# A four-layer kernel on one core: deeper, unrolled pipelining around two attentions, one transpose for the row maxima, and GpSimd adding the heads to the residual

## The chip, the cores and the metric

The kernel runs on 1 core of one Trainium2 chip. The metric is the device time in microseconds (us) of one execution. TensorE (PE; PEld is its weight load), VectorE (DVE), ScalarE (ACT), GpSimd (POOL) and SyncE (SP, which issues the DMAs here) run their own instruction streams and meet at semaphores.

## What is computed

A token array x of 8 sequences, 256 tokens and 128 features (float32) passes four residual layers, each on the layer norm of x:

```python
x = x + L0_attn(ln(x))   # causal linear attention, 16 heads of 8: running sums of k v^T and k, num / max(den, eps)
x = x + L0_ffn(ln(x))    # 8 experts: top 2 gates, then each expert takes the 128 best tokens of each sequence; gelu
x = x + L1_attn(ln(x))   # causal softmax attention, 16 heads of 64, low-rank keys and values
x = x + L1_ffn(ln(x))    # shared SwiGLU + 8 routed experts, top 2 within the better of two groups
```

In the kernel each head's query and output weights are folded with the key and value weights (A and N), so that scores are x A x^T and values are x N.

## The kernel before, in words

Tokens lie on partitions, 128 at a time: 16 chunks, 2 to a sequence. x stays in SBUF (X). Float32 products that need precision are made as three matmuls of a high and a low part (mm3, lines 258 to 262). The work has five stretches, and within each every engine has its own order of stages, written out by hand; semaphores say when a stage may begin.

**First attention** (lines 638 to 694 on DVE, 1071 on PE, 340 on POOL, 438 on ACT). Per chunk: DVE normalises (L646), PE transposes (L1027), ACT copies, PE projects to q, k, v (L1036), ACT makes exponentials, DVE makes the features (L655), POOL multiplies keys by values into 1152 columns (key_values, L328), PE sums them over the tokens with a causal matrix (states, L1054 and L1056; the carry from the first chunk of a sequence is L1066), DVE multiplies by the queries out of PSUM (L661), sums groups of 8 into num and den in SBUF (L668), guards and inverts den (L673, L675), multiplies num by it (L679, both operands in SBUF), PE transposes and projects (L1019, L1044), DVE adds to X (L686) and takes statistics (L601). The function tiles runs the stages over the chunks with a lag of 0 to 4 chunks for each stage, three blocks peeled and a hardware loop (Fori) between. POOL also cuts the low parts of the last layer's weights (cut_low, L336), and after the stretch subtracts a column from two weight arrays (L345 to L349).

**Gates and expert selection** (about 127 to 186 us). After a normalisation with logits, DVE computes the gates (L727 to L744) and 16 rounds of max and replace (L750, L751) on 64 rows, which end with L752 and L753. Beside that PE builds A and N: keys_values(0 to 3) (L1106, four blocks each, 128 rows contracted), then eight pairs of multiplied(i) (L1117, 64 rows contracted) and hidden0(i + 2) (L1096, 128 rows), ACT copying each out (made_high, gelu) and POOL cutting low parts (L356). When the last hidden0 is done POOL builds the bias array b2b (L363). spread(0) (L1149) on PE waits for L753 and for b2b, and starts the first sequence's expert layer.

**Second attention** (lines 1172 to 1264 on PE). 64 steps, one for each pair of heads of each sequence, all written out (a_steps). In step i PE runs in this order: project(i+2) (queries, 6 matmuls of 256 columns), slot, scores_t(i) (transposed scores, 6 matmuls), scores(i+1), attend(i-1) (6 matmuls in float32, 12 in the trace, L1247), turn_max(i+1) (four transposes of one column of row maxima, L1215), values(i+2) (3 matmuls of 512 columns). DVE runs low_queries (L794), slot, row_max (L805, L806), add_heads, layers. add_heads inverts the softmax sums (L816) and adds the two heads' outputs to X in four operations of 128 columns (L822). ACT copies the queries (L505), runs slot, the exponentials (L514), copies the row maxima as one row of 512 columns into q_hi (maxima, L523) and keeps the values (L533). POOL zeroes the non-causal halves (L379). A slot is a piece of a neighbouring layer in PSUM bank 7, by r = i mod 8: at r = 7 spread, at r = 0 outputs0 (the first expert layer of the next sequence, L1157 with 128 rows and L1158 with the 64 rows of self32 and b2b), at r = 4 its transposes, at r = 2 and 3 the transposes and gate logits of the sequence just finished. The layer norm of the finished sequence runs on DVE in layers: moments at r = 0 and 2 (L622 to L627), application at r = 1 and 3 (L633), with a power on POOL between. values(i) uses bank 7 too and waits for the slot's readers (lines 1259 to 1262).

**The end of the second attention.** In steps 60 to 63 DVE computes the second layer's gates for the sequences 0 to 6 (gate_part(0, ...), six parts of 2 to 7 small operations, L909 to L941). PE then runs hidden(0), attend(64), hidden(1), and the transposes and logits of the last sequence (lines 1309 to 1319) before outputs(0).

**Last layer.** For each sequence PE runs outputs(b) (the experts, L1331, and the shared half, L1339) and hidden(b+2); DVE weighs the experts' outputs by the gates (L972), gates the hidden activations (L874, L882, L886) and adds to X; POOL adds the eight experts (L396, L398, L402). After ffn(0, 0) DVE does all six parts of the gates of sequence 7 (lines 998 and 999); then a Fori loop runs two sequences at a time.

## Time and profile before

| | us |
|---|---|
| median of 3 runs | 643.58 (641.8 to 645.92) |
| the profiled execution | 642.98 |
| its span, first to last instruction | 641.3 |
| PE busy | 564.3 (88%) |
| DVE busy | 435.6 (68%) |
| ACT busy | 245.5 (38%) |
| POOL busy | 174.8 (27%) |

The profiled execution has 1.68 us outside its span. The mean granted TensorE clock is 0.931 of 2.4 GHz; a stretch shows either 1.0 (2.4 GHz) or 0.5 (1.2 GHz) or a mix over time. "x4" is a count of instructions; a float32 matmul shows as two. Busy times of PE include modelled ends.

### The profile page before, as it was taken

Reading aid. Unit: us, or ns where it says so; the run is one execution under the profiler, and the core shown is the slowest. Engines: PE = TensorE matmul, PEld = TensorE weight load, DVE = VectorE, ACT = ScalarE, POOL = GpSimd, SP = SyncE. Lnnn points to the kernel's source line nnn. Section 1 sums busy time; section 2 is a strip of 40 time slices with the busy share of each in tenths; the row PEclk is TensorE's granted clock in tenths of the full one; section 3 lists DMA queues with packets and bytes.
Section 4 is the critical chain, followed back from the end, with each engine's and each line's share of the span. In section 5 each row is a group of like instructions: output and inputs, shape, how many; then the busy total and the mean of one; then the engine's idle time right before and its main releaser. Section 6 shows DMA issues by size and latency. Waiting matters only on the chain.

```text
span 641.3 us, 10282 instructions
## 1 busy us (share of the span) xinstructions
PE 564.3 (88%) x3442; PEld 468.1 (73%) x3442; DVE 435.6 (68%) x1079; ACT 245.5 (38%) x476; POOL 174.8 (27%) x250
## 2 busy tenths in 40 slices
PE   1877776689969999999999999999999998779995
PEld 0444433386748888888888888888888897668984
DVE  3699899858333757667667666676676768686673
ACT  1222222145515545545535455455455543211210
POOL 2553344231410212112111111121121111236755
PEclk9987889856569999999999999999999999899998
DMA  6300000000000000000000000000000000000000
GB/s 176 123 14 20 13 13 14 1 1 0 2 1 2 1 1 2 1 0 2 2 1 1 2 1 1 1 2 2 1 2 1 1 2 1 0 10 8 16 16 16
DMA packets 7051, 7.57 MB, mean 12 GB/s; under 512 B 1888, under 2 KB 5920, under 8 KB 7008
## 3 DMA queue, kind: packets, MB, share of 16 engines
q1 hardware_dynamic: 7008, 7.01, 3.7%
q8 instruction: 25, 0.41, 0.3%
q14 instruction: 18, 0.15, 0.1%
HBM read 5.96 MB, written 1.05 MB: 11 GB/s over the span
## 4 chain that ended last, share of the span: by engine, by line
PE 58%; DVE 18%; issue 12%; POOL 8%; ACT 2%; DMA 1%; DVEq 0%; SPq 0%; POOLq 0%; ACTq 0%
PE PS L1247 13%; PE PS L260 8%; PE PS L261 7%; PE PS L262 7%; PE PS L1200 4%; PE PS L1215 3%; POOL mid L396 3%; DVE X L822 3%; PE PS L1202 2%; DVE mid L661 2%; PE PS L1117 2%; PE PS L1096 2%; POOL mid L398 2%; DVE early L668 2%; PE PS L1157 2%
## 5 line engine op out<-in xcount | busy, mean ns | idle before, releaser
L379 POOL TENSOR_SCALAR_AFFINE_SELECT pT<-pT 128x256 f32<-128x256 f32 x128 | 49.0, 407 | 258.9 <-ACT pT L514 258.9
L1247 PE MATMUL PS<-U,pT 128*128 128x129 f32 x768 | 96.3, 275 | 0.0
L1247 PEld LDWEIGHTS PS<-U,pT 128*128 128x128 f32 x768 | 91.5, 193 | 0.0
L822 DVE SCALAR_TENSOR_TENSOR X<-PS,rden,X 128x128 f32<-128x128 f32 x256 | 78.1, 347 | 4.5
L794 DVE TENSOR_TENSOR q_lo<-PS,q_hi 128x512 fp32r<-128x512 f32 x64 | 44.3, 692 | 50.3 <-ACT q_hi L505 50.0
L523 ACT CAST q_hi<-PS 1x512 fp32r<-1x512 f32 x64 | 36.8, 575 | 104.6 <-PE PS L1215 104.6
L514 ACT ACTIVATE pT<-PS 128x768 f32<-128x768 f32 x64 | 51.9, 810 | 52.0 <-PE PS L262 52.0
L805 DVE TENSOR_REDUCE negm<-PS 128x2 f32<-128x512 f32 x64 | 44.2, 691 | 40.5 <-PE PS L1202 40.5
L328 POOL TENSOR_TENSOR early<-mid,early 128x1152 f32<-128x1152 f32 (+1 forms) x16 | 35.0, 2185 | 60.0 <-DVE early L655 52.9
L260 PE MATMUL PS<-q_lo,x_hi 128*128 128x512 f32 (+1 forms) x128 | 46.4, 362 | 0.7 <-ACT q_hi L523 0.7
L1200 PE MATMUL PS<-x_hi,q_hi 128*128 128x256 f32 (+1 forms) x256 | 44.7, 286 | 0.0
L262 PE MATMUL PS<-q_hi,x_hi 128*128 128x512 f32 (+1 forms) x128 | 43.1, 337 | 0.0
L261 PE MATMUL PS<-q_hi,x_lo 128*128 128x512 f32 (+1 forms) x128 | 43.1, 336 | 0.0
L505 ACT CAST q_hi<-PS 128x512 fp32r<-128x512 f32 x64 | 37.5, 586 | 11.6 <-PE PS L262 4.1
L1215 PE MATMUL PS<-ident,negm 128*1 128x128 f32 x256 | 38.7, 274 | 3.1 <-DVE negm L806 3.1
L533 ACT COPY U<-PS 128x512 f32<-128x512 f32 x64 | 37.5, 587 | 9.1 <-PE PS L262 1.3
L260 PE MATMUL PS<-wlo,q_hi 128*128 128x512 f32 (+1 forms) x96 | 34.7, 362 | 6.1 <-DVE early L972 5.5
L1200 PEld LDWEIGHTS PS<-x_hi,q_hi 128*128 128x128 f32 x256 | 39.7, 193 | 0.2 <-issue 0.2
L260 PE MATMUL PS<-x_lo,A_hi 128*128 128x256 f32 x128 | 37.2, 290 | 1.2 <-DVE x_lo L780 1.0
L317 POOL TENSOR_TENSOR rstd<-veps,neghalf 128x2 f32<-128x2 f32 (+2 forms) x20 | 18.6, 932 | 70.7 <-DVE veps L627 52.6
L261 PE MATMUL PS<-x_hi,A_lo 128*128 128x256 f32 x128 | 36.9, 288 | 0.0
L262 PE MATMUL PS<-x_hi,A_hi 128*128 128x256 f32 x128 | 36.5, 285 | 0.0
(200 smaller groups left out, 1290.3 us busy)
## 6 DMA issues: line engine op xcount, KB each, us to landing
U<-in_wraw SPq DMA_DIRECT2D x4, 512.0 KB, 5.9
wstage<-in_wcut SPq DMA_DIRECT2D x16, 104.0 KB, 2.0
X<-in_x SPq DMA_DIRECT2D x4, 256.0 KB, 3.7
out<-X SPq DMA_DIRECT2D x8, 128.0 KB, 1.9
expand<-in_c_expand SPq DMA_DIRECT2D x1, 256.0 KB, 3.4
wqkv<-in_wqkv SPq DMA_DIRECT2D x1, 192.0 KB, 3.4
w1a<-in_w SPq DMA_DIRECT2D x1, 128.0 KB, 2.5
w2a<-in_w SPq DMA_DIRECT2D x1, 128.0 KB, 2.4
```

Source lines behind the costliest of these rows:

```text
L260: pe.matmul(dst, w[0], m[1], start=start, stop=False, skip_group_check=skip)
L261: pe.matmul(dst, w[1], m[0], start=False, stop=False, skip_group_check=skip)
L262: return pe.matmul(dst, w[0], m[0], start=False, stop=stop, skip_group_check=skip)
L379: last = pool.affine_select(out=blk, in_=blk, compare_op=ALU.is_ge, fill=0.0, base=0, pattern=[[0, 2], [1, 128]], channel_multiplier=-1)
L505: act.copy(q_hi[:, k % RING], PS[:, 0, :].rearrange("p (h t) -> p h t", h=2)).then_inc(s["a_qh"], 1)
L514: act.activation(pT[:, i % 2, :], PSf[:, 3 * 512:3 * 512 + 3 * S], ACT.Exp).then_inc(s["a_exp"], 1)
L794: v.tensor_tensor(q_lo[:, k % RING], PS[:, 0, :].rearrange("p (h t) -> p h t", h=2), q_hi[:, k % RING].bitcast(F32), ALU.subtract).then_in ...
L805: v.tensor_reduce(negm[:, k % 2, 1, :], PS[:, 1, :].rearrange("p (h t) -> p h t", h=2), AX_X, ALU.max, negate=True)
L822: last = v.scalar_tensor_tensor(out=Xb[:, b, c, :], in0=Y[:, h, c, 0:D], scalar=rden[:, k % 2, h, c, :], in1=Xb[:, b, c, :], op0=ALU.mult, ...
L1200: pe.matmul(PS[:, bank, keys * h:keys * h + keys], q_hi[:, r, h, 128 * c:128 * c + 128], x2_hi[:, b, 0:keys], start=(h == 0), stop=False, ...
L1215: last = pe.transpose(PS[0:1, 1, o:o + 128], negm[:, k % 2, c, h:h + 1], ident[:])
L1247: last = pe.matmul(Y[:, h, c, :], pT[:, k % 2, o:o + 128], u129[:, p // 2 % RING, kt, 2 * (p % 2) + h, :], start=(kt == 0), stop=(kt == c))
```

## The change

- **First attention.** tiles becomes chunks: fully written out, with lags of 0 to 6 and another order of the stages on every engine. The sum over groups of 8 is split in two: den to SBUF, num to PSUM, so that the multiplication by 1/den (attention) reads num from PSUM. The output projection moves from bank 7 to bank 6. The waits that went through a register (wait_apart in statistics1) become plain. POOL's subtraction (fold_out) moves into the stretch, behind chunk 8.
- **Gates and selection.** PE runs multiplied(0) and (1) before the gates' transposes and keys_values(2) and (3) behind them, then pairs hidden0(i), multiplied(i) for i = 2 to 7; ACT follows. b2b and self32 get 128 partitions: POOL zeroes b2b (128x1024) and fills 64 rows; the bias matmul in outputs0 contracts 128 rows. ACT runs one exponential of one element after made_high(7).
- **Second attention.** The row maxima lie 32 columns apart, and one transpose of 97 columns puts them on partitions 0, 32, 64 and 96; ACT copies them in four operations of 1x128 instead of one of 1x512. DVE divides both heads in one operation of 512 columns from PSUM into yn, and POOL adds the heads to each other and then to X (two operations of 128x256). moments3 waits for POOL's last add. The slot goes behind scores_t on PE, behind the exponentials on ACT, and behind row_max on DVE. The gates cover sequences 0 to 5 there and are spread over the steps 52, 54, 55, 57, 58 and 59.
- **End and last layer.** hidden(0) starts inside step 63; the transposes and logits of sequence 7 go behind outputs(0) and outputs(1), its gates (now sequences 6 and 7) behind ffn 1, 2 and 3; the loops are written out.

The diff, cut to its core and grouped by engine:

```diff
-GATE = (slice(0, C * (B - 1)), slice(C * (B - 1), NT))
+GATE = (slice(0, C * (B - 2)), slice(C * (B - 2), NT))
+GATE_STEP = NP * (B - 2) + 4
...
-        self32 = sb("self32", [B * E, S])
+        self32 = sb("self32", [128, S])
...
-        b2b = mid[0:B * E, 4 * S:4 * S + B * D].rearrange("p (b d) -> p b d", b=B)
+        b2b = mid[:, 4 * S:4 * S + B * D].rearrange("p (b d) -> p b d", b=B)
...
-        negm = sb("negm", [128, 2, C, 2])
+        negm = sb("negm", [128, 2, C, 2, 32])
+        yn = sb("yn", [128, 2, 2, C, D])
...
-        def tiles(eng, stages):
-            pipeline(eng, stages, C, NT, 3, 1, 4)
+        def chunks(eng, stages):
+            for p in range(NT + 6):
+                for lag, stage in stages:
+                    k = p - lag
+                    if 0 <= k < NT:
+                        stage(k, k % C, k // C)
...
# GpSimd
-            tiles(pool, ((1, key_values), (1, cut_low)))
+            chunks(pool, ((2, key_values), (2, cut_low), (2, fold_out)))
...
-            pool.tensor_tensor(b2b, b2a[:, None, :].broadcast_to([B * E, B, D]), rows[:, :, None].broadcast_to([B * E, B, D]),
+            pool.memset(b2b, 0.0).then_inc(s["s3_b2"], 1)
+            pool.wait_ge(s["s3_b2"], 1)
+            pool.tensor_tensor(b2b[0:B * E], b2a[:, None, :].broadcast_to([B * E, B, D]), rows[:, :, None].broadcast_to([B * E, B, D]),
                                ALU.mult).then_inc(s["s3_b2"], 1)
...
+            def add_heads(i):
+                k = i - 1
+                if not 0 <= k < NK:
+                    return
+                pool.wait_ge(s["a_yn"], k + 1)
+                pool.tensor_tensor(yn[:, k % 2, 0], yn[:, k % 2, 0], yn[:, k % 2, 1], ALU.add).then_inc(s["a_both"], 1)
+                pool.wait_ge(s["a_both"], k + 1)
+                if k >= 1:
+                    pool.wait_ge(s["a_add"], k)
+                pool.tensor_tensor(Xb[:, k // NP], Xb[:, k // NP], yn[:, k % 2, 0], ALU.add).then_inc(s["a_add"], 1)
...
-            a_steps(pool, (causal_zeros, root3))
+            a_steps(pool, (causal_zeros, add_heads, root3))
# ScalarE
-            tiles(act, ((4, turned_output), (1, exponentials), (1, cut_high), (0, turned_tokens)))
+            chunks(act, ((1, turned_tokens), (5, turned_output), (1, exponentials), (2, cut_high)))
...
+            made_high(0)
+            made_high(1)
             keys_values(2)
             keys_values(3)
-            for i in range(8):
+            for i in range(2, 8):
+                gelu(i)
                 made_high(i)
-                if i < 6:
-                    gelu(i + 2)
+            act.activation(warm[:], ones[0:1, 0:1], ACT.Exp)
...
-                act.copy(q_hi[0:1, k % RING], PS[0:1, 1, :].rearrange("p (h t) -> p h t", h=2)).then_inc(s["a_mc"], 1)
+                for c in range(C):
+                    for h in range(2):
+                        row = 32 * (2 * c + h)
+                        last = act.copy(q_hi[0:1, k % RING, h, 128 * c:128 * c + 128], PS[row:row + 1, 1, 0:128])
+                last.then_inc(s["a_mc"], 1)
...
-            a_steps(act, (high_queries, slot, exps, maxima, keep_values, beginning), last=NK)
-            turned3(B - 1)
-            logits3(B - 1)
+            a_steps(act, (high_queries, beginning, exps, slot, maxima, keep_values, gates), last=NK)
+            hidden_high(0, 0)
             tanh(1, 1)
             hidden_high(1, 1)
...
# VectorE
-                v.tensor_reduce(nd, mul.rearrange("p (n d) -> p n d", d=LD), AX_X, ALU.add).then_inc(s["s1_red"], 1)
+                v.tensor_reduce(den0[:], mul[:, D * LD:].rearrange("p (n d) -> p n d", d=LD), AX_X, ALU.add).then_inc(s["s1_den"], 1)
+                v.tensor_reduce(PS[:, 3 * c, 3 * D:4 * D], mul[:, 0:D * LD].rearrange("p (n d) -> p n d", d=LD), AX_X,
+                                ALU.add).then_inc(s["s1_num"], 1)
...
                 v.tensor_tensor(o0[:, c, :].rearrange("p (h e) -> p e h", h=LH),
-                                nd[:, 0:LH * LD].rearrange("p (e h) -> p e h", e=LD),
+                                PS[:, 3 * c, 3 * D:4 * D].rearrange("p (e h) -> p e h", e=LD),
                                 den0[:][:, None, :].broadcast_to([128, LD, LH]), ALU.mult).then_inc(s["s1_o"], 1)
...
-                v.tensor_tensor(X[:, k, :], X[:, k, :], PS[:, 7, 3 * D:4 * D], ALU.add).then_inc(s["s1_res"], 1)
+                v.tensor_tensor(X[:, k, :], X[:, k, :], PS[:, 6, 2 * D:3 * D], ALU.add).then_inc(s["s1_res"], 1)
...
-            tiles(v, ((0, apply1), (3, times_queries), (3, sums), (1, features), (3, attention), (4, residual1), (4, statistics1)))
+            chunks(v, ((4, times_queries), (4, sums), (6, statistics1), (0, apply1), (4, guard), (2, features), (4, attention), (5, residual1)))
...
                 v.wait_ge(s["a_rec"], k + 1)
-                if k >= 1:
-                    v.wait_ge(s["a_yn"], k)
-                for h in range(2):
-                    for c in range(C):
-                        last = v.scalar_tensor_tensor(out=Xb[:, b, c, :], in0=Y[:, h, c, 0:D], scalar=rden[:, k % 2, h, c, :],
-                                                      in1=Xb[:, b, c, :], op0=ALU.mult, op1=ALU.add)
...
-                last.then_inc(s["a_yn"], 1)
+                if k >= 2:
+                    v.wait_ge(s["a_add"], k - 1)
+                v.tensor_tensor(yn[:, k % 2], Y[:, :, :, 0:D], rden[:, k % 2].broadcast_to([128, 2, C, D]), ALU.mult).then_inc(s["a_yn"], 1)
...
-                v.wait_ge(s["a_yn"], NP * (b + 1))
+                v.wait_ge(s["a_add"], NP * (b + 1))
                 moments(b, link, b * 2, "a3")
...
+            def gates(i):
+                if i == GATE_STEP:
+                    v.wait_ge(s["a3_lgs"], B - 2)
+                for part, step in enumerate((0, 2, 3, 5, 6, 7)):
+                    if i == GATE_STEP + step:
+                        gate_part(0, part)
-            a_steps(v, (low_queries, slot, row_max, add_heads, layers, beginning), last=NK)
+            a_steps(v, (low_queries, row_max, slot, add_heads, layers, gates), last=NK)
...
+            for b in range(B):
+                if b == 1:
+                    low3(B - 1)
                 weigh(b, 0, 0)
...
+                if b == 0:
+                    apply3(B - 1)
...
-            ffn(0, 0)
-            v.wait_ge(s["a3_lgs"], B)
-            for part in range(len(GATE_PARTS)):
-                gate_part(1, part)
+                for part in {1: (0,), 2: (1, 2), 3: (3, 4, 5)}.get(b, ()):
+                    if part == 0:
+                        v.wait_ge(s["a3_lgs"], B)
+                    gate_part(1, part)
...
# TensorE
-            tiles(pe, ((4, turn_output), (4, project_output), (1, project1), (2, states), (0, turn_tokens), (1, carry)))
+            chunks(pe, ((5, turn_output), (1, turn_tokens), (3, states), (5, project_output), (1, project1), (2, carry)))
...
             hidden0(1)
-            keys_values(2)
-            keys_values(3)
+            multiplied(0)
+            multiplied(1)
...
-            for i in range(8):
+            keys_values(2)
+            keys_values(3)
+            for i in range(2, 8):
+                hidden0(i)
                 multiplied(i)
-                if i < 6:
-                    hidden0(i + 2)
...
-                for h in range(2):
-                    for c in range(C):
-                        o = S * h + 128 * c
-                        last = pe.transpose(PS[0:1, 1, o:o + 128], negm[:, k % 2, c, h:h + 1], ident[:])
-                last.then_inc(s["a_mT"], 1)
+                four = negm[:, k % 2].rearrange("p c h n -> p (c h n)")[:, 0:97]
+                pe.transpose(PS[0:97, 1, 0:128], four, ident[:]).then_inc(s["a_mT"], 1)
...
-            a_steps(pe, (project, slot, scores_t, scores, attend, turn_max, values), last=NK)
-            for name in ("a_ql", "a_mc", "a_max", "a_exp"):
-                pe.wait_ge(s[name], NK)
-            hidden(0, 0)
+            def beginning(i):
+                if i == NK - 1:
+                    for name in ("a_ql", "a_mc", "a_max"):
+                        pe.wait_ge(s[name], NK)
+                    hidden(0, (0, 1))
+            a_steps(pe, (project, beginning, scores_t, slot, scores, attend, turn_max, values), last=NK)
+            hidden(0, (2,))
+            pe.wait_ge(s["a_exp"], NK)
+            hidden(0, (3,))
             attend(NK)
-            hidden(1, 1)
-            turn3(B - 1)
-            logits3(B - 1)
+            hidden(1, range(4))
...
+                if b == 1:
+                    pe.wait_ge(s["f_pr"], 4 * b + 3)
+                    logits3(B - 1)
+                if b + 2 < B:
+                    hidden(b + 2, range(4))
+                if b == 0:
+                    pe.wait_ge(s["f_pr"], 4 * b + 3)
+                    turn3(B - 1)
```

## Rows read from the trace of the kernel before

**Rows 1.** Windows by stretch: us, busy of PE, PEld, DVE, ACT, POOL, PEclk, DMA, GB/s
```profile
147.00:173.00 26.00, 24.56 (x81) 17.93 (x80) 16.98 (x58) 12.87 (x29) 7.56 (x7) 0.56 0.00 1
...
186.00:519.00 333.00, 325.49 (x2359) 290.52 (x2358) 216.45 (x598) 163.96 (x277) 54.89 (x132) 0.99 0.01 1
```

**Rows 2.** Groups by line and shape: busy us, mean ns | idle before
```profile
L679 DVE TENSOR_TENSOR o<-early,den 128x128 f32<-128x128 f32 x16 | 31.6, 1978 | 0.9
```

**Rows 3.** Timeline of the first attention: start, us, engine, line, operation
```profile
21.36 1.36 DVE L661 TENSOR_TENSOR mid<-PS,early 128x1152 f32<-128x1152 f32 x1 [2.67 <-PE PS L1054]
...
80.76 2.19 POOL L328 TENSOR_TENSOR early<-mid,early 128x1152 f32 x1 [3.98 <-DVE early L655]
...
80.88 2.31 DVE L679 TENSOR_TENSOR o<-early,den 128x128 f32<-128x128 f32 x1
...
120.46 0.39 DVE L679 TENSOR_TENSOR o<-early,den 128x128 f32<-128x128 f32 x1
...
126.60 0.29 DVE L601 BATCH_NORM_STATS2 stats<-X 128x6 f32<-128x128 f32 x1
```

**Rows 4.** Timeline between the attentions
```profile
131.62 2.19 DVE L704 TENSOR_SCALAR o<-X,mv,rstd 128x128 f32<-128x128 f32 x2
...
140.60 3.40 PE L1106 MATMUL PS<-wdt,U 128*128 128x128 f32 x16
...
162.42 2.07 PE L1096 MATMUL PS<-mid,w1a 128*128 128x256 f32 x4
...
165.54 0.28 DVE L753 TENSOR_SCALAR self<-rank 64x256 f32<-64x256 f32 x1
...
172.98 1.89 POOL L363 TENSOR_TENSOR mid<-b2a,rows 64x1024 f32<-64x1024 f32 x1
...
174.97 0.38 PE L1149 MATMUL PS<-selb,expand 64*128 64x256 bf16 x2
```

**Rows 5.** The chain that ended last: steps r = 0, 1 and the next 0
```profile
285.44 1.34 PE PS L1247 x12
...
290.34 1.36 PE PS L1247 x12
...
329.65 1.34 PE PS L1247 x12
```

**Rows 6.** Timeline of three steps of the second attention
```profile
290.38 0.69 DVE L805 TENSOR_REDUCE negm<-PS 128x2 f32<-128x512 f32 x1 [0.40 <-PE PS L1202]
...
313.25 0.60 PE L1215 MATMUL PS<-ident,negm 128*1 128x128 f32 x4
...
313.61 0.48 PE L260 MATMUL PS<-N_lo,x_hi 128*128 128x512 f32 x1
...
325.57 0.71 PE L1157 MATMUL PS<-w2a,mid 128*128 128x128 f32 x4
...
327.68 0.50 PE L260 MATMUL PS<-q_lo,x_hi 128*128 128x512 f32 x1
```

**Rows 7.** Groups by line and shape that the new operations are nearest to
```profile
L822 DVE SCALAR_TENSOR_TENSOR X<-PS,rden,X 128x128 f32<-128x128 f32 x256 | 78.1, 347 | 4.5
...
L523 ACT CAST q_hi<-PS 1x512 fp32r<-1x512 f32 x64 | 36.8, 575 | 104.6 <-PE PS L1215 104.6
...
L972 DVE TENSOR_TENSOR early<-PS,gate 128x512 f32<-128x512 f32 x32 | 22.0, 687 | 19.8 <-PE PS L262 17.0 <-POOL mid L398 2.2 <-DVE gate L941 0.5
...
L398 POOL TENSOR_TENSOR mid<-mid 128x256 f32<-128x256 f32 x16 | 11.8, 738 | 1.3
...
L418 ACT COPY xT<-PS 128x128 f32<-128x128 f32 x16 | 4.3, 266 | 20.8 <-PE PS L1027 20.8
```

**Rows 8.** Timeline of the end of the attention and the last layer
```profile
536.76 0.50 PE L260 MATMUL PS<-q_lo,x_hi 128*128 128x512 f32 x1 [0.66 <-ACT q_hi L523]
...
554.20 0.47 PE L260 MATMUL PS<-wlo,q_hi 128*128 128x512 f32 x1 [0.37 <-issue]
...
571.82 0.50 PE L260 MATMUL PS<-wlo,q_hi 128*128 128x512 f32 x1 [3.42 <-DVE early L972]
```

More of the change, by code:

```diff
@@ L310, in _ @@
             pool.memset(xn2[:, :, 0:1], 1.0)
+            pool.memset(negm[:], 0.0)
+            pool.memset(self32[:], 0.0)
             pool.memset(neghalf[:], -0.5).then_inc(s["nh"], 1)
@@ L1109, in multiplied @@
             def multiplied(i):
+                pe.wait_ge(s["m_kvs"], 2 if i < 2 else 4)
                 if i >= 2:
@@ L1295, in slot, with hidden @@
                     logits3(b)
-            def hidden(b, par):
-                if from_(b, 1):
+            def hidden(b, ns):
+                if b >= 1:
                     pe.wait_ge(s["f_g"], b)
                 x3 = (x3_hi[:, b, :], x3_lo[:, b, :])
-                for n in range(4):
+                for n in ns:
                     for m in range(2):
@@ L1325, in outputs @@
                         k = 4 * b + 2 * c + n
-                        if from_(k, 3):
+                        if k >= 3:
                             pe.wait_ge(s["f_pr"], k if 2 * c + n == 0 else k - 2 if 2 * c + n == 3 else k - 3)
+                        if 2 * c + n == 2 and b in (1, 2):
+                            for name in (("a3_xs", "a3_hi", "a3_lo"), ("a3_lgs",))[b - 1]:
+                                pe.wait_ge(s[name], B)
                         for m in range(2):
@@ L1341, in outputs @@
                 last.then_inc(s["f_sh"], 1)
-            outputs(0, 0)
-            with pe.Fori(0, B // 2 - 1) as i:
-                hidden(2 * i + 2, 0)
-                outputs(2 * i + 1, 1)
-                hidden(2 * i + 3, 1)
-                outputs(2 * i + 2, 0)
-            outputs(B - 1, 1)
+            for b in range(B):
+                outputs(b, b % 2)
+                if b == 1:
+                    pe.wait_ge(s["f_pr"], 4 * b + 3)
+                    logits3(B - 1)
+                if b + 2 < B:
[3 more added lines that the diff above has]
+                    turn3(B - 1)
 _INS = ["x", "wqkv0", "wout0", "wgate0", "bgate0", "w1_0", "b1_0", "w2_0", "b2_0", "wcut", "wgate1", "bgate1", "wdt", "wraw",
```

155 lines of the change are left out of this document (68 added, 87 removed).

## The prediction, made before the changed kernel was run

> **What bounds the kernel now.** I read the windows by stretch first, then the chain of waits, then the timeline inside one period of each stretch; the groups by line give the durations. No one engine bounds the whole, so each stretch is priced alone.
>
> In the second attention PE is the bound: it is busy 325.5 of 333 us at a granted clock of 0.99 [rows 1]. The chain walks from attend to attend: a step without a slot takes 290.34 - 285.44 = 4.90 us, and a whole sequence of eight steps 329.65 - 285.44 = 44.2 us [rows 5], so the five slots cost 44.2 - 8 x 4.90 = 5.0 us beyond the plain steps. Only what shortens PE's own instructions, or a wait of PE, pays here.
>
> In the first attention DVE is the bound, and by a stall. From the first multiplication by the queries (21.36) to the last statistics (126.60) 16 chunks take 105.2 us, 6.58 each [rows 3]. The division by den, 128 columns, takes 1.98 us on average [rows 2]. It begins inside GpSimd's key_values (80.76 to 82.95) and ends just behind it (83.19); at 120.46, with GpSimd idle, it takes 0.39 [rows 3]. It waits for GpSimd, not for data.
>
> Between them PE runs at 1.2 GHz: clock 0.56 over 26 us, busy 24.6 [rows 1]. One half of a pair takes 2.07 us there [rows 4], so a pair of multiplied and hidden0 takes 4. The selection on DVE is done at 165.8, but spread(0) can start only at 174.97, behind PE's pairs and GpSimd's b2b (172.98 to 174.87) [rows 4].
>
> At the end PE waits for DVE: from scores_t(63) to outputs(0) 554.20 - 536.76 = 17.4 us pass, and 3.42 us of PE idle stand before 571.82, while DVE computes gates [rows 8].
>
> **The change part by part.** Base: the profiled execution, 642.98 us (span 641.3 and 1.68 outside it), 0.6 under the median of the runs.
>
> A. First attention. Num in PSUM takes the division out of GpSimd's way: 1.98 - 0.39 = 1.59 us less per chunk, 6.58 to 4.99 [rows 2, 3]. The split of the sum adds one operation's fixed part, some 0.1 to 0.2, and the longer lags give PE, ACT and GpSimd a whole chunk for what sat in the chain; the register waits and the loop's ends go. GpSimd's 2.19 then lies beside the division (PSUM), the residual (PSUM) and the next multiplication by the queries (PSUM), so it should block none of them. Late next is PE: where it falls to 1.2 GHz a causal sum takes twice as long and the stages behind it wait. I take 5.4 per chunk, bounds 4.9 and 6.0: 16 x (6.58 - 5.4) = -18.9 (-27 to -9).
>
> B. fold_out inside that stretch: two normalisations that stood 2.19 us behind GpSimd's subtraction [rows 4] should take about 0.8 (two of 0.39, an estimate from [rows 3]): -1.4. GpSimd has over 2 us to spare in each chunk to hide it; without that cover it costs the same once.
>
> C. Between the attentions. The selection (ends 165.8, minus what A and B move) stays; the question is PE's clock. The new order puts 16 matmuls of keys_values and 4 of hidden0, all with 128 rows, straight behind the gates' transposes. Such a run of L1106 took 3.40 us at half speed at 140.60 [rows 4] and PE came out of it at full speed. If that repeats, six pairs take about 2.05 each (ACT's three copies and a gelu are as long), PE is done some 0.5 us before the selection, and b2b is last: the memset of 1024 columns (an estimate of 1.1) and 1.89 [rows 4] behind the last hidden0 end near 167.3. So 174.97 - 167.3 = -7.6. If the clock stays low, six pairs at 4 and the longer b2b (+1.1) end near 177: +2.1. I take the first, because a dense run with 128 rows is the only thing in this stretch that raised the clock. The early exponential is worth nothing: its table load lay beside PE's work.
>
> D. Second attention. Four transposes keep PE from 313.25 to 313.61, 0.36 [rows 6]; one takes about 0.10 (a matmul of this width follows another after 1.34/11 = 0.12 at most [rows 5]): -0.26, a step of 4.64. Four ACT copies of 1x128: the nearest row is 0.266 for 128 columns, the old one 0.575 for 512 [rows 7], so 0.8 to 1.1 together; the transpose delivers 0.3 earlier and scores_t has 0.5 us to spare, so they stay hidden (bounds 0.7 and 4 x 0.575 = 2.3; the upper one is a rival). DVE's four operations of 0.347 become one of about 0.687 (L972: same width, PSUM, a broadcast factor): -0.7 per step, off the path. GpSimd's two adds of about 0.738 each [rows 7] fit into a step in which GpSimd has 0.8 us of work.
>
> Per sequence: eight steps, -2.08. outputs0 takes 327.68 - 325.57 = 2.11 [rows 6] for 12 matmuls, with a gap at each change between 128 and 64 rows; with 128 rows throughout 12 x 0.12 = 1.43: -0.68. Of the 5.0 us of slots that leaves 5.0 - 2.1 = 2.9, of which the slots' own matmuls are about 1.33; the other 1.57 are waits for the values' copy, which scores_t in front now covers: -1.57. Against it, the slot is read by DVE only behind row_max, and values(i) waits for that reader: about 0.27 at outputs0 and at two transposes, 0.54 at spread (its operation has 512 columns): +1.35. At r = 0 moments3 waits for GpSimd: behind the division come 2 x 0.738 and handovers where four DVE operations were, and the residual now stands before it: some 1.25 later, against 0.40 that DVE had to spare at 290.38 [rows 6]: +0.84. At r = 1 and 3 the normalisation meets GpSimd's adds: +0.2 each. Sum -1.74, seven times -12.2; the last sequence, without most slots, -2.1. The gates now sit in steps 52 to 59, 0.7 to 2 us in each against some 1.7 that DVE has free there: 0 if all fits, 7 if GpSimd's adds hold them back each time; I take +4. Together -10.3 (-20 to -1).
>
> The Trainium skill, page SBUF — State Buffer, section "SBUF: two separate sides", says the pair of ports that GpSimd and VectorE share is an exclusive lock for a whole instruction, taken by a GpSimd operation and by a VectorE operation with two SBUF inputs or in a two-port mode. The 2.31 against 0.39 of [rows 3] agrees with that. The same rule speaks against the new adds: they hold the pair where the normalisations and gate operations run; that is the third rival.
>
> E. End. From scores_t(63) to outputs(0) 17.4 us. The work of PE in it: hidden twice, 24 matmuls of about 0.12 each, 2 x 2.9; scores_t 1.1; two attends of 1.43; some 0.3 of waits: 10.0, once no gate stands before hidden_gated(0) and the transposes of sequence 7 come later: -7.4; and about 1 us in steps 60 to 62, where gates held row_max back: -8.4 (-11 to -5).
>
> F. Last layer. The 3.42 of PE idle goes; the moved transposes and logits cost 0.7, and the gates of two sequences inside ffn 1 to 3 about 1 us where PE has little slack: -1.7 (-3 to +1). The written-out loop changes nothing else: PE is the bound in both.
>
> Sum: -18.9 - 1.4 - 7.6 - 10.3 - 8.4 - 1.7 = -48.3, so 642.98 - 48.3 = 594.7.
>
> **The rivals.** First: the clock stays at 1.2 GHz through the pairs of C. For it: the pairs mix 64 and 128 rows, and such pairs never rose above 0.56 before [rows 1]. Against it: the dense run ahead of them. It gives 594.7 + 9.7 = 604.4.
>
> Second: the first attention is not DVE's. If PE, at half speed part of the time, or the ring of waits round PE and GpSimd holds a chunk at 6.0, A is -9.3 and the time 604.3. Against it: PE's work per chunk at full speed is about 4 us.
>
> Third: the shared lock in full. GpSimd's adds, 1.5 us per step, stand right behind the division, where DVE normalises (r = 1, 3) and computes gates: each of 14 normalisations loses 0.9 instead of 0.2, the gates 7 instead of 4: +9.8 + 3, and 607.5. For it: [rows 3] and the 2.19 of [rows 4]. By the rule of the Trainium skill's page SBUF — State Buffer, same section, this is the case to expect wherever both meet; against it stands only that the adds may be over before the division's successor needs the port.
>
> Fourth, slower than before: ACT's small copies cost what one row of 512 costs. Their place is between the transpose and scores_t(i+1): with four at c each, scores_t is late once 4c exceeds about 1.25, that is c over 0.31; at c = 0.575 a step loses 1.05 us and 64 steps 67: 662. It decides against the whole change from c = 0.5 on, where a step loses 0.75. Against it: 0.266 for 128 columns [rows 7].
>
> **How the numbers follow.** Forecast 594.7 with chance 0.50, its own range 584 to 603; clock in C 0.25, 604.4; first attention held by PE 0.10, 604.3; the lock in full 0.13, 607.5; ACT's copies 0.02, 662. The low end takes A at 4.9 and the gates at 0: 594.7 - 8 - 4 = 582.7; the high end takes the clock and most of the lock together: 604.4 + 8.6 = 613. A measurement of this kernel can tell about 1%, 6.4 us, from no change. Only the fourth rival, and a pile of all the others beyond their prices, comes near that: faster 0.95, same 0.03, slower 0.02.
>
> **What would show it.** A: the division in the first attention at 0.3 to 0.4 us with GpSimd running beside it, and multiplications by the queries 5.4 us apart. C: granted clock near 1.0 over the pairs and spread(0) about 0.5 to 2 us behind L753's successor. D: steps without a slot at 4.64, one transpose before the values, ACT's four copies within 1.1 us; DVE waiting for GpSimd at each r = 0. E: 10 us from scores_t(63) to outputs(0). F: no PE idle of 3 us behind outputs(1). The prediction is wrong if the plain step stays at 4.9 (then something other than the transposes fills it), if chunks of the first attention stay above 6, or if GpSimd's adds show well over 0.74 each.

## The result, and the profile after

The changed kernel takes 578.5 us (median of five runs, 577.94 to 581.32) against 643.27 (five runs, 641.8 to 645.92): ratio 0.8999, 95% interval 0.8967 to 0.9032. The forecast was 594.7 with a range down to 582.7, so the sign was right and the gain was under-estimated: 65 us instead of 48. The profiled execution has a span of 576.2 (before 641.3). By stretch, in us:

| stretch | before | after | gained | predicted |
|---|---|---|---|---|
| A, first multiplication by the queries to GpSimd's first power behind the stretch | 106.2 | 77.4 | 28.9 | 18.9 |
| B and C, from there to the multiplication by the masks | 47.9 | 41.5 | 6.4 | 9.0 |
| D, from there to the 60th attend | 349.0 | 329.3 | 19.7 | 10.3 |
| E, 60th attend to outputs(0) | 29.7 | 23.5 | 6.3 | 8.4 |
| F, outputs(0) to the end | 87.1 | 83.5 | 3.6 | 1.7 |

0.3 us more lie ahead of the first row. Two terms carry the miss: A by 10.0 and D by 9.4. No run below undoes E or F by itself, so the causes given for their 9.9 us are read from the timelines alone.

The page of the changed kernel, busy time of each engine:

```profile
PE 516.8 (90%) x3250; PEld 439.2 (76%) x3250; DVE 386.1 (67%) x903; ACT 267.6 (46%) x669; POOL 269.9 (47%) x381
```

Windows by stretch (columns as in [rows 1]):

```profile
21.00:96.00 75.00, 64.90 (x226) 37.92 (x224) 68.66 (x152) 21.91 (x86) 42.74 (x34) 0.99 0.07 19
...
121.00:135.00 14.00, 13.37 (x79) 10.27 (x77) 13.02 (x44) 11.89 (x26) 7.74 (x7) 1.00 0.00 1
...
167.00:470.00 303.00, 296.91 (x2154) 270.68 (x2154) 195.50 (x451) 181.97 (x451) 142.19 (x251) 1.00 0.01 1
```

The second row answers to the 26 us at clock 0.56 of [rows 1]: the pairs now run at 2.4 GHz. In the third GpSimd's 142 us stand where 55 stood.

Groups by line and shape (busy us, mean ns | idle before), the answer to [rows 2, 7]:

```profile
L551 ACT CAST q_hi<-PS 1x128 fp32r<-1x128 f32 x256 | 66.0, 258 | 105.1 <-PE PS L1234 102.8
...
L401 POOL TENSOR_TENSOR yn<-yn 128x256 f32<-128x256 f32 x64 | 47.5, 742 | 102.1 <-DVE yn L855 102.1
...
L855 DVE TENSOR_TENSOR yn<-PS,rden 128x512 f32<-128x512 f32 x64 | 44.3, 691 | 2.4 <-DVE rden L851 0.2
...
L664 DVE TENSOR_SCALAR xn<-X,mv,rstd 128x127 f32<-128x127 f32 x16 | 7.7, 527 | 0.8 <-POOL rstd L324 0.8
...
L653 DVE BATCH_NORM_STATS2 stats<-X 128x6 f32<-128x128 f32 x32 | 7.7, 282 | 12.3 <-POOL X L405 12.3
...
L716 DVE TENSOR_TENSOR o<-PS,den 128x128 f32<-128x128 f32 x16 | 6.3, 392 | 0.5
```

The division fell from 1978 to 392 ns and the durations of the new operations came as estimated (0.69, 0.74, four copies of 0.258). L664 and L653 show the price of GpSimd's adds: the normalisation takes 527 ns, and DVE waits 12.3 us in all for the last add of a sequence.

The chain of waits (start, us): multiplications by the queries in the first attention, and two attends that lie one sequence apart:

```profile
44.09 1.28 DVE mid L692
...
53.33 1.28 DVE mid L692
...
56.24 1.97 DVE xn L677
...
64.29 1.28 DVE mid L692
...
212.47 1.34 PE PS L1265 x12
...
253.98 1.34 PE PS L1265 x12
```

Two chunks take 9.24 us (4.62 each), except the pair in which GpSimd runs fold_out: the normalisation beside it takes 1.97 us instead of 0.33, and the pair 10.96. DVE's timeline shows what a pair is made of: one chunk of 4.28 us in which DVE is never idle, and one of 4.96 in which the addition to X waits 0.53 us for PE's projection.

```profile
64.20 1.35 DVE L692 TENSOR_TENSOR mid<-PS,early 128x1152 f32<-128x1152 f32 x1
...
68.48 1.34 DVE L692 TENSOR_TENSOR mid<-PS,early 128x1152 f32<-128x1152 f32 x1
...
73.24 0.29 DVE L722 TENSOR_TENSOR X<-X,PS 128x128 f32<-128x128 f32 x1 [0.53 <-PE PS L1064]
73.44 1.35 DVE L692 TENSOR_TENSOR mid<-PS,early 128x1152 f32<-128x1152 f32 x1
```

A sequence takes 41.50 (44.2 in [rows 5]). Of its three steps without a slot (plain steps, 4.90 before) only one falls to 4.59; the other two stay at 4.89, as the attends of PE's timeline show:

```profile
305.46 1.50 PE L1265 MATMUL PS<-U,pT 128*128 128x129 f32 x12
...
310.35 1.50 PE L1265 MATMUL PS<-U,pT 128*128 128x129 f32 x12
...
314.94 1.50 PE L1265 MATMUL PS<-U,pT 128*128 128x129 f32 x12
```

The timeline behind the selection:

```profile
134.44 1.89 POOL L375 TENSOR_TENSOR mid<-b2a,rows 64x1024 f32<-64x1024 f32 x1
...
135.07 2.63 DVE L788 TENSOR_SCALAR selb<-rank 64x256 bf16<-64x256 f32 x1
...
136.29 2.52 POOL L366 TENSOR_TENSOR N_lo<-made,N_hi 128x512 fp32r<-128x512 f32 x2
...
137.62 1.43 DVE L789 TENSOR_SCALAR self<-rank 64x256 f32<-64x256 f32 x1
...
139.20 0.58 PE L1170 MATMUL PS<-selb,expand 64*128 64x256 bf16 x2 [4.83 <-DVE self L789]
```

L753 in [rows 4], now L789, took 0.28 us. Both selections now stand inside GpSimd's operations, and PE waits 4.83 us for them.

### The profile page after: what moved, and what is told of

It reads as the page before. It is cut to its first block, busy times and chain, and to the rows that moved or that the text cites. A ratio compares the mean times of both kernels' runs of the same rounds, so it can differ in the third digit from the quotient of the medians.

```text
span 576.2 us, 9740 instructions
## 1 busy us (share of the span) xinstructions
PE 516.8 (90%) x3250; PEld 439.2 (76%) x3250; DVE 386.1 (67%) x903; ACT 267.6 (46%) x669; POOL 269.9 (47%) x381
## 4 chain that ended last, share of the span: by engine, by line
PE 61%; DVE 21%; issue 8%; POOL 5%; ACT 3%; DMA 1%; SPq 0%; POOLq 0%; DVEq 0%; ACTq 0%
PE PS L265 12%; PE PS L267 10%; PE PS L266 10%; PE PS L1265 10%; PE PS L1221 4%; PE PS L1086 2%; PE PS L1076 2%; PE PS L1223 2%; DVE mid L692 2%; PE PS L1234 1%; DVE rank L787 1%; PE PS L1057 1%; DVE top L786 1%; DVE negm L841 1%; DVE q_lo L830 1%
## 5 line engine op out<-in xcount | busy, mean ns | idle before, releaser
L551 ACT CAST q_hi<-PS 1x128 fp32r<-1x128 f32 x256 | 66.0, 258 | 105.1 <-PE PS L1234 102.8
L401 POOL TENSOR_TENSOR yn<-yn 128x256 f32<-128x256 f32 x64 | 47.5, 742 | 102.1 <-DVE yn L855 102.1
L830 DVE TENSOR_TENSOR q_lo<-PS,q_hi 128x512 fp32r<-128x512 f32 x64 | 44.2, 690 | 64.5 <-ACT q_hi L530 64.3
L841 DVE TENSOR_REDUCE negm<-PS 128x2 f32<-128x512 f32 x64 | 44.2, 691 | 36.0 <-PE PS L1223 36.0
L405 POOL TENSOR_TENSOR X<-X,yn 128x256 f32<-128x256 f32 x64 | 48.1, 751 | 5.0
L1221 PE MATMUL PS<-x_hi,q_hi 128*128 128x256 f32 (+1 forms) x256 | 47.7, 298 | 0.0
L855 DVE TENSOR_TENSOR yn<-PS,rden 128x512 f32<-128x512 f32 x64 | 44.3, 691 | 2.4 <-DVE rden L851 0.2
L335 POOL TENSOR_TENSOR early<-mid,early 128x1152 f32<-128x1152 f32 x16 | 35.1, 2191 | 22.4 <-DVE early L686 22.4
L265 PE MATMUL PS<-q_lo,x_hi 128*128 128x512 f32 (+1 forms) x128 | 43.8, 342 | 0.5 <-ACT q_hi L551 0.5
L530 ACT CAST q_hi<-PS 128x512 fp32r<-128x512 f32 x64 | 37.8, 590 | 5.7 <-PE PS L267 4.2
```

The source lines that it names most:

```text
L265: pe.matmul(dst, w[0], m[1], start=start, stop=False, skip_group_check=skip)
L401: pool.tensor_tensor(yn[:, k % 2, 0], yn[:, k % 2, 0], yn[:, k % 2, 1], ALU.add).then_inc(s["a_both"], 1)
L405: pool.tensor_tensor(Xb[:, k // NP], Xb[:, k // NP], yn[:, k % 2, 0], ALU.add).then_inc(s["a_add"], 1)
L551: last = act.copy(q_hi[0:1, k % RING, h, 128 * c:128 * c + 128], PS[row:row + 1, 1, 0:128])
L830: v.tensor_tensor(q_lo[:, k % RING], PS[:, 0, :].rearrange("p (h t) -> p h t", h=2), q_hi[:, k % RING].bitcast(F32), ALU.subtract).then_in ...
L841: v.tensor_reduce(negm[:, k % 2, 1, :, 0], PS[:, 1, :].rearrange("p (h t) -> p h t", h=2), AX_X, ALU.max, negate=True)
```

## The experiments

Ratios are to the kernel before, with the 95% interval.

### First attention: the lock (VectorE held while GpSimd runs) or the lags

**num_sbuf**

```diff
-v.tensor_reduce(PS[:, 3 * c, 3 * D:4 * D], mul[:, 0:D * LD]...
+v.tensor_reduce(num0, mul[:, 0:D * LD]...
```

> The changed kernel with one thing undone: num goes back to SBUF, so the division in the first attention reads two SBUF tiles again, with the new lags and the written-out loop kept. Theory 1 (the division held by GpSimd is the main part of the 29 us, the new lags the smaller one): the division starts 0.03 us behind GpSimd's key_values and is held to its end, so it takes about 2.0 us instead of 0.39; VectorE is the bound, so a chunk goes from 4.62 to about 6.2 us and 16 chunks cost about 25 us: the time is about 603. Theory 2 (the new lags are the main part): chunks stay under 5.3 us, and the time under 589.

602.8 us, 0.9354 (0.9305 to 0.9404). Stretch A takes 101.1 us. On DVE and GpSimd:

```profile
81.68 2.41 DVE L717 TENSOR_TENSOR o<-early,den 128x128 f32<-128x128 f32 x1
```

```profile
81.66 2.19 POOL L336 TENSOR_TENSOR early<-mid,early 128x1152 f32<-128x1152 f32 x1 [1.53 <-DVE early L687]
```

The division starts 0.02 behind key_values and ends 0.24 behind it. From first to last multiplication by the queries a chunk takes 6.28 us against 4.69. Theory 1 holds in its number. The division itself is 2.02 us longer (2.41 for 0.39) and the chunk only 1.59: the rest falls into waits, among them the 0.53 for PE, which is gone. The run keeps every other edit of the stretch (lags, orders of stages, plain waits, the bank of the projection, fold_out), so those, called the lags below, are not told apart.

**before_num_psum**

```diff
-v.tensor_reduce(nd, mul...).then_inc(s["s1_red"], 1)
+v.tensor_reduce(den0[:], mul[:, D * LD:]...).then_inc(s["s1_red"], 1)
+v.tensor_reduce(PS[:, 3 * c, 3 * D:4 * D], mul[:, 0:D * LD]...).then_inc(s["s1_red"], 1)
```

> The kernel before with one thing changed: num goes to PSUM and den is summed apart, with the old lags and loop (states and carry wait for the division instead of the multiplication, since num lies in their bank). Theory 1 (the lock is the main part): the division falls from 1.98 to 0.39 us, a chunk from 6.58 to about 5.0, and the time by about 24 us to about 619. Theory 2 (the new lags are the main part): the stall goes, but the chain of one chunk through PE, ScalarE and GpSimd takes its place; a chunk stays above 5.9 us and the time above 632.

626.1 us, 0.9715 (0.9663 to 0.9767). Neither: a chunk takes 5.76, stretch A 93.1. The division is at 0.39, but (groups of the first attention, then DVE's timeline):

```profile
L646 DVE TENSOR_SCALAR xn<-X,mv,rstd 128x128 f32 x8 | 7.0, 879 | 1.3 <-issue 1.3
...
L646 DVE TENSOR_SCALAR xn<-X,mv,rstd 128x128 f32<-128x128 f32 x4 | 5.0, 1252 | 0.0
```

```profile
86.12 0.42 DVE L655 SCALAR_TENSOR_TENSOR early<-PS,mid 128x256 f32<-128x256 f32 x1 [0.71 <-ACT mid L430]
...
87.67 0.29 DVE L601 BATCH_NORM_STATS2 stats<-X  x1 [0.21 <-DVE X L688]
87.88 1.22 DVE L646 TENSOR_SCALAR xn<-X,mv,rstd 128x128 f32<-128x128 f32 x1
```

In the kernel before the same two groups of normalisations took 0.35 and 0.41 on average; with the division free, key_values falls on the normalisation instead (here from 86.83 to 89.02; the normalisation ends at 89.10). Besides, features wait for ScalarE and the statistics for their register. The time holds another gain, behind the stretch: the masks come 42.2 us behind the power instead of 47.9, and PE ran the pairs there at 2.4 GHz (clock 1.00 from 138 to 153) though nothing was edited in that part.

**norm_moved**

```diff
-tiles(v, ((0, apply1), (3, times_queries), (3, sums),
+tiles(v, ((3, times_queries), (0, apply1), (3, sums),
```

> before_num_psum (the kernel before with num in PSUM) with the normalisation of the next chunk moved behind the multiplication by the queries in VectorE's order. Theory 1 (with the division free, the lock of GpSimd's key_values has passed to the normalisation, 0.88 and 1.25 us there against 0.35 to 0.40 before): the normalisation goes back to about 0.4 us, a chunk from 5.76 to about 5.1, and the time from 626.1 to about 616. Theory 2 (the old lags hold the chunk, the longer normalisation only fills a wait): a chunk stays above 5.5 us and the time above 622.

623.7 us, 0.9673 (0.9615 to 0.9730). The normalisation falls to 0.37 and 0.46, a chunk to 5.40, stretch A to 87.3 (5.8 less). So the lock had moved on, as theory 1 says; but 5.40 is not 5.1: in every second chunk the features wait for ScalarE (1.52, 1.52 and 1.42 us at 70.24, 81.32 and 92.30), so the old lags hold the rest. Against before_num_psum nearly all of it is lost again behind the stretch, where the pairs ran at 1.2 GHz (next part), in the execution that was traced: it took 626.51 us, the other one 620.9.

Stretch A as two by two: 106.2 (neither), 101.1 (num_sbuf, lags alone), 93.1 (before_num_psum, PSUM alone), 77.4 (both). The parts alone give 5.1 and 13.1, together 28.9: 10.7 us belong to neither alone.

### Between the attentions: the clock, and the lock

**old_pairs** and **gap_pairs**, both from the changed kernel

```diff
# old_pairs, TensorE (ScalarE alike)
-multiplied(0); multiplied(1); <gates' transposes>; keys_values(2); keys_values(3); pairs (hidden0, multiplied) 2 to 7
+keys_values(2); keys_values(3); <gates' transposes>; pairs (multiplied(i), hidden0(i + 2))
# gap_pairs, TensorE
-multiplied(0); multiplied(1); <gates' transposes>
+<gates' transposes>; multiplied(0); multiplied(1)
```

> The changed kernel with the old order between the attentions on TensorE and ScalarE: keys_values(2) and (3) ahead of the gates' transposes, all of multiplied and hidden0 as pairs behind them. Theory 1 (as predicted: the dense run of 128-row matmuls in the new order raises the clock for the pairs): the pairs run at 1.2 GHz, about 4 us a pair, b2b comes some 8 us later and the time is about 586. Theory 2 (the clock falls only where TensorE stood idle for a while ahead of the pairs, 1.44 us in the kernel before, 0.5 to 0.6 in the changed one): the idle stays under 0.8 us, the pairs take about 2.2 us and the time is 577 to 580.

> The changed kernel with multiplied(0) and (1) moved behind the gates' transposes, so that TensorE stands idle about 2.3 us ahead of the transposes instead of 0.6, and the matmuls behind are the same. Theory 1 (the run of matmuls behind the transposes sets the clock): the pairs keep about 2.2 us, and the time is 578 to 581. Theory 2 (the idle ahead of them lets the clock fall): the pairs take about 4 us, and the time is 583 to 588.

579.2 (0.9004, 0.8914 to 0.9095) and 581.1 us (0.9034, 0.8953 to 0.9115). PE in old_pairs:

```profile
122.05 0.41 PE L1154 MATMUL PS<-ident,route 128*64 128x128 f32 x2 [0.53 <-DVE route L779]
122.85 1.16 PE L1137 MATMUL PS<-kvT,U 64*128 64x128 f32 x8 [0.38 <-ACT kvT L489]
123.93 1.13 PE L1115 MATMUL PS<-mid,w1a 128*128 128x256 f32 x4
```

and in gap_pairs:

```profile
122.00 0.64 PE L1153 MATMUL PS<-ident,route 128*64 128x128 f32 x2 [2.28 <-DVE route L780]
122.56 3.10 PE L1138 MATMUL PS<-kvT,U 64*128 64x128 f32 x16
125.80 3.41 PE L1126 MATMUL PS<-wdt,U 128*128 128x128 f32 x16
129.05 1.03 PE L1116 MATMUL PS<-mid,w1a 128*128 128x256 f32 x4
```

With the old order the pairs still run at 2.4 GHz, so the new order isn't what raises the clock in the changed kernel. In gap_pairs the clock is low behind an idle of 2.28 us (0.52 from 122 to 129) and high again behind the 16 matmuls of keys_values (1.00 from 129 to 142); 16 matmuls of multiplied(0) and (1), with 64 rows, stand between the idle and that run, so what follows the transposes isn't quite the same as in the changed kernel. So old_pairs bears out theory 2, and gap_pairs half of each: the clock fell over the idle and came back over the dense run, so that the pairs were fast and the time is nearer theory 1's.

**before_new_pairs**: the new order alone, in the kernel before.

> The kernel before with the new order of TensorE and ScalarE between the attentions alone: multiplied(0) and (1) ahead of the gates' transposes, keys_values(2) and (3) behind them, then the pairs. TensorE is idle 1.44 us ahead of the transposes there, after which the clock was low for all pairs of the old order. Theory 1 (idle ahead lowers the clock, and a run of 16 matmuls of 128 rows behind it raises it again, as in gap_pairs): keys_values(2) and (3) run at 1.2 GHz, about 3.4 us, the pairs behind them at 2.4 GHz, 2.2 us each, the multiplication of the masks comes about 5 us earlier behind the first attention than in the kernel before, and the time is 637 to 640. Theory 2 (once lowered, the clock stays low through the pairs, whatever runs behind): the pairs take 4 us, and the time is 642 to 646.

639.8 us, 0.9931 (0.9902 to 0.9961), so 0.7% and clear of 1, PE:

```profile
151.78 0.41 PE L1136 MATMUL PS<-ident,route 128*64 128x128 f32 x2 [1.56 <-DVE route L745]
152.03 1.95 PE L1107 MATMUL PS<-wdt,U 128*128 128x128 f32 x16
153.82 1.03 PE L1097 MATMUL PS<-mid,w1a 128*128 128x256 f32 x4
```

The time is theory 1's (the masks come 40.9 us behind the power instead of 47.9), its detail is not: keys_values ran at 2.4 GHz at once. Against it norm_moved, with the old order and 1.25 us of idle:

```profile
130.85 0.41 PE L1136 MATMUL PS<-ident,route 128*64 128x128 f32 x2 [1.25 <-DVE route L746]
131.19 1.16 PE L1119 MATMUL PS<-kvT,U 64*128 64x128 f32 x8
132.28 1.77 PE L1098 MATMUL PS<-mid,w1a 128*128 128x256 f32 x4
133.98 2.07 PE L1119 MATMUL PS<-kvT,U 64*128 64x128 f32 x8
```

Over these traces: behind 0.46 to 0.60 us of idle the clock stays with either order (0.46 in before_num_psum, with the old one); behind 1.56 us it stays where keys_values follow (before_new_pairs); behind 1.25 and 1.44 us it falls during the first pair where the pairs follow (norm_moved, the kernel before), and then doesn't return in 24 us of pairs. One execution of each kernel was traced, and the clock can differ between two: those of norm_moved have a mean of 0.942 (the traced one) and 0.956. So, as far as these traces go, the order is an insurance against an idle that the changed kernel doesn't have. What decides the length of that idle (the clock rose at a different place in keys_values(0) and (1), and with it PE's end) wasn't tried.

**b2b_early**, from the changed kernel

```diff
-b2b = mid[:, 4 * S:4 * S + B * D]...
+b2b = sb("b2b", [128, B, D])
-chunks(pool, ((2, key_values), (2, cut_low), (2, fold_out)))
+chunks(pool, ((2, key_values), (2, cut_low)))
+fold_out(NT // 2, 0, 0); <b2b from b2a and rows>
...
+pool.wait_ge(s["s2_sel"], 1)
 made_low(7)
```

> The changed kernel with b2b in a buffer of its own, zeroed at the start and filled by GpSimd behind the first attention's last chunk, fold_out there too, and the last of the low parts behind the selection. Theory 1 (the selection's last two operations, 2.63 and 1.43 us instead of 0.28 each, are held by GpSimd's b2b and low parts, and one normalisation of 1.97 us by fold_out): the two fall to 0.28, the multiplication of the masks comes 3.4 us earlier behind the selection, the pair of chunks with fold_out takes 9.24 instead of 10.96, and the time is 573 to 575. Theory 2 (something else ends last there, TensorE's pairs or a load): under 2 us gained in all, over 576.5.

571.9 us, 0.8872 (0.8838 to 0.8907). The selection's last operations:

```profile
133.41 0.29 DVE L788 TENSOR_SCALAR selb<-rank 64x256 bf16<-64x256 f32 x1
133.62 0.28 DVE L789 TENSOR_SCALAR self<-rank 64x256 f32<-64x256 f32 x1
```

From the power to the masks 37.8 us pass instead of 41.5, and stretch A takes 75.2 instead of 77.4. Theory 1, with 6.6 us by the medians and 5.6 by the spans where some 5 were expected, so the time is a little below its 573 to 575. Three things moved at once; the rows give some 2.2 us to fold_out (stretch A) and 3.7 to b2b and the low part (power to masks).

### Second attention: one part undone at a time, in the changed kernel

```diff
# heads_dve (GpSimd's add_heads and its wait in moments3 go)
-v.tensor_tensor(yn[:, k % 2], Y[:, :, :, 0:D], rden..., ALU.mult)
+v.scalar_tensor_tensor(out=Xb[:, b, c, :], in0=Y[:, h, c, 0:D], scalar=rden[...], in1=Xb[:, b, c, :], ...)   # x4
# four_turns
-pe.transpose(PS[0:97, 1, 0:128], four, ident[:])
+pe.transpose(PS[0:1, 1, o:o + 128], negm[:, k % 2, c, h, 0:1], ident[:])   # x4; ScalarE copies 1x512 once
# slot_first, TensorE (ScalarE and VectorE alike)
-(project, beginning, scores_t, slot, scores, attend, ...)
+(project, slot, beginning, scores_t, scores, attend, ...)
# bias64
-pe.matmul(PS[:, bank, t], self32[:, t], b2b[:, b, :], ...)
+pe.matmul(PS[:, bank, t], self32[0:B * E, t], b2b[0:B * E, b, :], ...)
```

> The changed kernel with the heads added on VectorE as before: four operations of 128 columns into X, no GpSimd adds, moments3 waits for VectorE. Theory 1 (VectorE is off the path in the attention, so moving the adds gave nothing and costs the wait of moments3): plain steps stay at 4.59 us, the step behind moments3 falls from 4.89 to 4.59, seven times -0.3, and the time is 575 to 578. Theory 2 (the 0.7 us that VectorE saves per step is what closed the waits): plain steps go to 4.7 or more, and the time is above 585.

574.6 us, 0.8925 (0.8895 to 0.8955): faster than the whole change, and just below theory 1's 575. Plain steps stay at 4.60; but the step that gains is the one of turn3, 4.82 instead of 5.38, and 0.55 a sequence is twice what theory 1 gave. DVE behind the last division of a sequence:

```profile
203.57 1.25 DVE L858 SCALAR_TENSOR_TENSOR X<-PS,rden,X 128x128 f32<-128x128 f32 x4
204.86 0.49 DVE L653 BATCH_NORM_STATS2 stats<-X 128x6 f32<-128x128 f32 x2
```

against the changed kernel:

```profile
203.78 0.69 DVE L855 TENSOR_TENSOR yn<-PS,rden 128x512 f32<-128x512 f32 x1
206.15 0.49 DVE L653 BATCH_NORM_STATS2 stats<-X 128x6 f32<-128x128 f32 x2 [1.67 <-POOL X L405]
```

The 0.56 us saved in the division come back as 1.67 of waiting; the queries' low part, row_max and PE's transpose stand behind it.

> The changed kernel with the row maxima turned by four transposes and copied in one operation of 512 columns on one partition, as before. Theory 1 (the transposes are the gain of the plain step): a plain step goes from 4.59 back to 4.90 us, and 62 steps cost about 19 us: the time is about 597. Theory 2 (the gain of the plain step comes from elsewhere, the order or VectorE): a plain step stays under 4.75 and the time under 588.

587.1 us, 0.9110 (0.9061 to 0.9159). Plain steps go back to 4.89, but a sequence only from 41.50 to 42.71: two of its steps were 4.89 already, because the values wait for the slot's reader there. The plain step is theory 1's, the time lies under theory 2's bound of 588: theory 1 with half its price.

> The changed kernel with the old order of the slot on all engines: ahead of scores_t on TensorE, ahead of the exponentials on ScalarE, ahead of row_max on VectorE. Theory 1 (as predicted: the values wait less for their copy, but wait for the slot's late reader, and the two nearly cancel): a sequence goes from 41.50 to about 41.7 us and the time to 578 to 581. Theory 2 (the order is a main part of what the prediction missed in the attention): a sequence takes over 42.2 us, the time is above 583.

590.8 us, 0.9179 (0.9114 to 0.9243). A sequence takes 43.24: theory 2. PE's waits:

```profile
209.11 0.35 PE L1234 MATMUL PS<-ident,negm 128*97 128x128 f32 x1 [0.63 <-DVE negm L842]
...
211.23 0.44 PE L1029 MATMUL PS<-ident,xn 128*128 128x128 f32 x2 [0.36 <-ACT U L562]
...
222.39 0.41 PE L1029 MATMUL PS<-ident,xn 128*128 128x128 f32 x2 [0.49 <-DVE xn L664]
```

The slot waits for the values' copy (0.26 to 0.36 each), its transposes also for the normalisation, and row_max is late behind DVE's slot operation. All three steps without a slot take 4.60 here, so one transpose brings its 0.30 in each of them, and the later slot takes it back in two. The adds on GpSimd have a part in this price: at r = 2, where the transposes wait for the normalisation, the step takes 6.23 us here and 5.63 in the kernel before.

> The changed kernel with the bias matmul of outputs0 over 64 rows again, and of the memset of b2b only one element left. Theory 1 (the change between 128 and 64 rows costs 0.68 us per outputs0): the step at r = 0 goes from 6.48 to about 7.16 us, eight times, and the time to about 583; the selection gains nothing from the missing memset, since GpSimd's later operations hold VectorE as long. Theory 2 (PE hides it, or the rows cost nothing): the step stays under 6.65 and the time under 580.

585.4 us, 0.9106 (0.9043 to 0.9169). The step with outputs0 takes 7.27 instead of 6.49: theory 1, 0.78 for the expected 0.68.

Undone one at a time the four parts come to 1.21 (transposes) + 1.74 (slot) + 0.78 (rows) - 0.55 (heads) = 3.18 us a sequence, where the whole gained 2.71: their prices overlap and can't simply be added.

### Put together

**better** is b2b_early with heads_dve, and attend ahead of hidden(0) in step 63.

> b2b_early together with the heads added on VectorE as in heads_dve, and in step 63 attend ahead of the first half of hidden(0), where TensorE stood idle 1.20 us. If the three add up: 574.6 - 5.1 - 1.2 = 568.3. If the VectorE adds of the last steps hold the gates up more, or the selection is not the bound: 570 to 573.

569.8 us, 0.8840 (0.8813 to 0.8867), 8.7 below the changed kernel and between the two expectations. A sequence takes 40.95 and the masks follow 37.8 behind the power, as in its parts; from the 60th attend to outputs(0) it takes 23.3 us against 23.8 in heads_dve, since attend(62) then waits 1.53 us for DVE's adds: the 1.2 us became 0.5.

## Why the prediction was right or wrong

**A, the large miss.** The step that failed is the one from 4.99 us a chunk, which the division leaves, to 5.4, with 4.9 as the bound: the new lags were taken for a risk (PE late, half speed). Instead they took another 0.38 us off each chunk (6.66 from first to last multiplication before, 6.28 in num_sbuf), in waits that were named ("the register waits and the loop's ends go") and priced at nothing; a chunk came out at 4.69, fold_out's 1.72 included. With the old lags the features also wait for ScalarE, 0.71 in before_num_psum and up to 1.52 in norm_moved. PE ran at full speed (clock 0.99 in the stretch), and DVE waits for it for 0.53 us in every second chunk. The bound should have been the sum of DVE's own operations, 4.28 us in a chunk without a wait, not the old chunk less one stall. The term of the division was right: undone in the new order it costs 6.28 - 4.69 = 1.59 us a chunk, the number that was predicted. That it fits so closely is luck, since the division itself changed by 2.02 and not by 1.59. before_num_psum shows the other half: without the new order the lock only finds the next operation, so the two parts can't be priced apart.

**B.** "GpSimd has over 2 us to spare in each chunk to hide it": it has, and the price fell on DVE's normalisation: 1.72 us in that pair of chunks, more than the 1.4 it saves. The time to spare was looked for on GpSimd, and it was DVE that had none.

**C.** Clock and order came as forecast, 2.4 GHz over the pairs, but by luck: the reason given (the dense run) isn't the one in the changed kernel. There the pairs keep 2.4 GHz behind an idle of 0.53 us with the old order too (old_pairs), and in before_num_psum they have it with no edit in this part. In the kernel before the dense run is worth 5 us (639.8 for 644.8 beside it). The step that failed is "b2b is last": its new place, earlier because the pairs are faster, puts it on the selection's last two operations, 2.63 + 1.43 for 0.57. b2b_early gives that back.

**D, the second miss.** A sequence gained 2.71 us where 1.74 was predicted, seven times. The failed step is the slot: 1.57 of waits covered less 1.35 of new waits, 0.22 net. Undone it costs 1.74: the covered waits were more, since the transposes' wait for the normalisation and row_max's delay weren't counted, and the new waits less, 0.30 + 0.30 + 0.34 a sequence in the values. The heads cost 0.55, not 1.24, though the normalisation beside the adds came as said (0.53 for 0.34, so 0.19 each for 0.2). In the other direction the transposes bring 1.21 a sequence, not 2.08: the one plain step where nothing else waits gained 0.31 (predicted 0.26), and the values' wait hides it in two others. The second size that failed is the gates: up to the 60th attend they took some 0.5 us (steps of 4.80 for 4.59 and 5.69 for 5.38), not 4.

**E.** From scores_t(63) to outputs(0) 8.9 us pass (10.0 predicted), but half of hidden(0) now stands ahead of it, with 1.20 us of idle behind the maxima's copy, and the last gate part holds row_max and PE back by 0.78 behind the 60th attend: 6.3 for 8.4.

**F.** PE's idle behind outputs(1) is 0.84 instead of 3.42, as forecast; the end also comes 1.4 us sooner behind PE's last long wait (12.9 us for 14.3), which wasn't in the sum.

**The rivals.** The low clock, the ring at 6.0 and ScalarE's copies (four in 1.07 us, hidden) didn't come. The lock in full came where it wasn't looked for: in the second attention it cost 0.19 per normalisation, but 1.7 us at fold_out and 3.5 at the selection. The Trainium skill, page SBUF — State Buffer, section "SBUF: two separate sides", counts an operation in a two-port mode among those that take the pair, not only one with two SBUF inputs; the normalisation and L788, which read one SBUF tile each, were held (1.97 us for 0.33 and 2.63 for 0.28), which agrees if they run in such a mode (no run here shows the mode), while the search for the maxima, also one SBUF tile, ran at 0.40 to 0.42 beside GpSimd. The prediction applied the rule to the division, and as a rival to the normalisations and gates of the second attention; to fold_out's new place and to the selection's last operations it did not.

## What to carry to other kernels

Where an engine is the bound by a stall, price a new schedule from the sum of that engine's own operations, and list every operation that the staller can meet next: freeing one without moving the others gave less than half here (13.1 of 28.9 us). Work handed to an idle engine is paid at its handovers; here two adds on GpSimd cost 4 us, and the wide division that they allowed left the plain step as it was (4.59 for 4.60), because DVE was off the path. And undo the parts one at a time: two of them (the adds on GpSimd, 4 us; the place of fold_out, some 2) cost time inside a change that gained 10%.

## What the runs showed that was not expected

A VectorE operation that meets a row of GpSimd operations can miss the gap between them: L788 began inside b2b's operation (134.44 to 136.33), and ended at 137.70, behind the first of the two low parts that followed at once (136.29, 1.26 each). And TensorE's clock can stay low while the engine has no idle at all: in norm_moved it was busy 24.00 of 24 us from 132 to 156 at a clock of 0.51, with 64-row and 128-row matmuls in turn, behind an idle of 1.25 us that ended at 130.85; in before_num_psum the same matmuls ran at 1.00 from 138 to 153. What sets the two apart, beyond the idle ahead of them, wasn't tried.
